# A transformer block on one core: another order of the pipeline, with the half-array products together and the feed-forward in one step

## The chip, the cores and the metric

The kernel runs on one core of one Trainium2 chip. The metric is the device time of one execution in microseconds (us); lower is better. The kernel before has a median of 379.27 us over three runs (377.38 to 379.43).

## What is computed

The inputs are 16 sequences of 128 tokens of width 128 and 16 contexts of 120 tokens of width 96, all in float32. A gated cross-attention (one head of width 128) is added to x; then a gated stack of two layers follows. Each layer is a windowed attention with 8 heads of width 64 and a gated feed-forward with hidden width 341.

```
x = x + tanh(g_xattn) * xattn(layernorm(x), ctx)
x = x + tanh(g_ffn) * stack(layernorm(x))
layer(x):                         # 16 x 128 x 128
    q, k, v = split(shift(x) @ wqkv)          # 128 -> 3 * 512
    q, k = rotary(l2norm(q) * qs), rotary(l2norm(k) * ks)
    o = softmax(mask(8 * q k^T)) v            # 8 heads of 64
    x = x + o @ wo
    h = layernorm(shift(x)) @ w1 + b1         # 128 -> 2 * 341
    a, g = split(h)
    return x + (a * gelu(g)) @ w2 + b2
```

## The kernel before, in words

Everything stays on the chip. An *item* is one sequence in one layer: 32 items, items 0 to 15 for layer 0, 16 to 31 for layer 1. Four items make a *group*, for which the cross-attention (groups 0 to 3) and the feed-forward (groups 0 to 7) are done together, 512 tokens wide.

Each engine has its own program, one function `step(n, at, on)` called for n = -18 or so to 31 by `pipeline` (line 236). `at(d)` is item n + d, so the offset d says how far ahead of step n an operation works. Within a step the operations stand in an order written out by hand, and an engine never passes over a waiting instruction; engines wait for each other by semaphores. So the order inside a step and the offsets d are the whole plan. `x_at(n, early)` places cross-attention work of group g in step 4g - early, and `in_step(n, late)` places feed-forward work of group G in step 4G + late.

What one item passes, with its engine and line: `project_q`, `project_k`, `project_v` (PE, 409, a full-array product, 512 wide); `squares` (ACT, 842) and `turns` (DVE, 1150 and 1153) read q and k from their banks; `squared` (DVE, 1161), `clamped` (POOL, 356), `lengths` (ACT, 846 and 851: 1/length into `rr`), `rotate` and `unit_k` (POOL, 344, 351); `rows_T` (PE, 644: 16 half-array transposes) and `rows_out` (ACT, 937); `scores_` (PE, 671, half-array); `maxima_` (DVE, 1169) and `weights` (ACT, 923), each in two halves; `inverse` (DVE, 1176) and `normalise` (POOL, 337); `weights_T` (PE, 644, half-array) and `weights_out` (ACT, 928); `v_rows` (ACT, 942); `attend` (PE, 696: the product with v, half-array) and `heads_out` (ACT, 933); `out_proj` (PE, 703) and `attn_residual` (DVE, 1183). A group's feed-forward is `tokens_of_h` (PE, 717), `h_statistics` (DVE), `h_rstd` (ACT, 946 and 950), `rstd_rows` (PE), `h_scaled` (DVE, 1198), `hidden` (PE, 584 and 585; three chunks), `chunk` (ACT, 963: Gelu, with a table load ahead and one behind it), `gate` (DVE, 1208), `back` (PE, 619) and `update` (DVE, 1216). In the cross-attention `norm_out`, `results`, `exps`, `values_out` and others run on ACT, `stats_out`, `stack_in`, `residual`, `maxima`, `sums` on DVE, and `x_scores`, `values`, `probs_T`, `out_T` on PE.

PSUM has eight banks, named QB, KB, FB, TQ, TK, SA, SB, OB (line 176). Before, q and k take QB and KB; rows_T writes TQ and TK, and v takes TQ after it; scores and weights_T share SA and SB; attend and out_proj share OB; hidden uses TQ/TK for chunks 0 and 2 and QB/KB for chunk 1, so feed-forward work stands between the operations of steps 4G + 6 and 4G + 7. FB serves the transposes of a whole group and `back`.

The last two groups are done in a tail (`tail_step`): group 6's feed-forward beside the last two items, and group 7's behind them.

## Time and profile before

| | |
|---|---|
| median of three runs | 379.27 us (377.38 to 379.43) |
| profiled execution | 376.6 us, its span 374.8 us |
| busy: PE, ACT, DVE, POOL | 350.3 (93%), 309.1 (82%), 293.6 (78%), 207.6 (55%) us |
| mean granted clock of TensorE | 0.986 |
| chain that ended last | PE 60%, DVE 15%, ACT 10% |

PE is TensorE's products, PEld its weight loads, ACT ScalarE, DVE VectorE, POOL GpSimd. Busy time is a mean over stretches with different limits, so the timeline of each engine and the busy time by stretch matter more than these shares. The duration of an instruction includes its latency: the next one on the same engine often starts about 0.1 us (PE: more) before it ends, so the cost of an instruction in a dense row is the distance from its start to the next start.

### The profile page before, as it was taken

The page shows a single profiled execution, that of the slowest core. Times are in us where ns is not written, and L with a number is a line of the kernel's source. Part 1 is how long each engine was busy: PE and PEld are TensorE (multiplying, and loading weights), DVE is VectorE, ACT ScalarE, POOL GpSimd, SP SyncE. Part 2 cuts the span into 40 slices and gives each one's busy share as a digit, 9 for nine tenths or more (in the row PEclk, how much of TensorE's full clock was granted, in tenths as well). Part 3 has the DMA queues.
Part 4 walks back from the last instruction along what each step waited for, and adds up shares of the span by engine and source line. Part 5 has one row for each costly group of instructions (what it writes and reads, how often), then busy time and mean ns, then how long its engine had stood idle before and what let it go on. Part 6 is the DMA issues. An engine that isn't in the chain of part 4 may idle for free.

```text
span 374.8 us, 9057 instructions
## 1 busy us (share of the span) xinstructions
PE 350.3 (93%) x3038; PEld 233.7 (62%) x3038; DVE 293.6 (78%) x1172; ACT 309.1 (82%) x910; POOL 207.6 (55%) x222
## 2 busy tenths in 40 slices
PE   6987798998996999999999999999999998998976
PEld 6774475676764556655765576657665766575554
DVE  3767998998997669986998699869986998594343
ACT  3467689999995899998999899989998998799531
POOL 1666757677663447664776377637763776163000
PEclk9899999999997999999999999999999999999999
DMA  7900000000000000000000000000000000000001
GB/s 239 347 22 1 2 1 3 3 1 2 2 3 0 2 0 3 2 1 2 3 2 0 3 1 3 2 3 0 2 3 0 3 2 3 28 2 3 29 2 56
DMA packets 2547, 7.31 MB, mean 19 GB/s; under 512 B 413, under 2 KB 653, under 8 KB 2501
## 3 DMA queue, kind: packets, MB, share of 16 engines
q1 hardware_dynamic: 1701, 4.41, 3.5%
q10 hardware_dynamic: 720, 1.99, 1.6%
q8 instruction: 25, 0.41, 0.4%
q0 software_dynamic: 80, 0.33, 0.3%
q14 instruction: 21, 0.17, 0.2%
HBM read 5.68 MB, written 1.05 MB: 18 GB/s over the span
## 4 chain that ended last, share of the span: by engine, by line
PE 60%; DVE 15%; ACT 10%; issue 3%; DVEq 0%; ACTq 0%
PE ps L409 16%; PE ps L671 7%; PE ps L644 7%; PE ps L703 6%; PE ps L696 6%; PE ps L584 5%; ACT pp L923 4%; PE ps L585 4%; PE ps L619 4%; DVE pp L1169 3%; DVE cs L1150 2%; DVE sn L1153 2%; DVE ss L1161 1%; PE ps L636 1%; ACT sqr L842 1%
## 5 line engine op out<-in xcount | busy, mean ns | idle before, releaser
L409 PE MATMUL ps<-wqkv_raw,xs 128*128 128x512 f32 x192 | 100.3, 623 | 2.8 <-DVE sn L1153 2.7
L923 ACT ACTIVATE pp<-pp,nm 128x128 f32<-128x128 f32 x256 | 99.0, 394 | 0.1
L344 POOL TENSOR_TENSOR cs<-cs,sn 128x512 f32<-128x512 f32 x64 | 81.5, 1275 | 7.8 <-DVE sn L1153 7.3
L337 POOL TENSOR_TENSOR pp<-pp,pri 128x512 f32<-128x512 f32 x64 | 66.3, 1040 | 18.5 <-DVE pri L1176 17.8
L1169 DVE CUSTOM_DVE_ANT_0 pp<-ps,tb,rr 128x128 f32<-128x128 f32 x256 | 74.4, 347 | 0.5
L356 POOL TENSOR_SCALAR ssc<-ss 128x16 f32<-128x16 f32 x32 | 7.8, 244 | 92.9 <-DVE ss L1161 92.9
L1150 DVE TENSOR_TENSOR cs<-ps,ctab 128x512 f32<-128x512 f32 x64 | 43.8, 685 | 9.6 <-ACT sqr L842 9.4
L923 ACT ACTIVATION_READ_ACCUMULATOR pp<-pp,nm 128x1 f32 x256 | 49.5, 193 | 0.0
L409 PEld LDWEIGHTS ps<-wqkv_raw,xs 128*128 128x128 f32 x192 | 31.0, 189 | 28.0 <-issue 23.3
L671 PEld LDWEIGHTS ps<-rT 64*128 64x128 f32 x512 | 32.0, 191 | 23.1 <-issue 23.1
L1161 DVE TENSOR_REDUCE ss<-sqr 128x16 f32<-128x1024 f32 x32 | 38.5, 1204 | 9.8 <-ACT sqr L842 9.8
L1153 DVE TENSOR_TENSOR sn<-ps,stab 128x512 f32<-128x512 f32 x64 | 43.5, 680 | 0.0
L842 ACT ACTIVATE sqr<-ps 128x512 f32<-128x512 f32 x64 | 37.7, 589 | 4.0 <-PE ps L409 3.7
L671 PE MATMUL ps<-rT 64*128 64x128 f32 x512 | 38.1, 289 | 0.9 <-ACT pT L928 0.9
L703 PEld LDWEIGHTS ps<-oT,wo_raw 128*128 128x128 f32 x256 | 32.1, 191 | 10.7 <-issue 5.3
L937 ACT ACTIVATE rT<-ps 128x1024 f32<-128x1024 f32 x32 | 32.4, 1013 | 5.2 <-PE ps L644 5.2
L928 ACT ACTIVATE pT<-ps 128x1024 f32<-128x1024 f32 x32 | 32.4, 1014 | 4.6 <-PE ps L644 4.6
L703 PE MATMUL ps<-oT,wo_raw 128*128 128x128 f32 x256 | 34.9, 279 | 1.3 <-ACT oT L933 1.0
L696 PE MATMUL ps<-pT,vv 128*64 128x128 f32 x512 | 35.8, 283 | 0.1
L351 POOL TENSOR_TENSOR cs<-cs,rr 128x512 f32<-128x512 f32 x32 | 33.4, 1042 | 4.2 <-ACT rr L851 2.0
L1208 DVE SCALAR_TENSOR_TENSOR uu<-ps,b_all,gl 128x512 f32<-128x512 f32 (+1 forms) x24 | 17.9, 749 | 19.0 <-ACT gl L963 18.9
L696 PEld LDWEIGHTS ps<-pT,vv 128*64 128x64 f32 x512 | 28.0, 139 | 3.4 <-issue 0.9
(140 smaller groups left out, 569.8 us busy)
## 6 DMA issues: line engine op xcount, KB each, us to landing
wqkv_raw<-in_wqkv_dram SPq DMA_DIRECT2D x2, 768.0 KB, 15.4
out_dram<-shared SPq DMA_DIRECT2D x4, 256.0 KB, 2.3
w_raw<-in_w_dram ACTq DMA_DIRECT2D x1, 682.0 KB, 8.6
xt<-in_x_dram SPq DMA_DIRECT2D x2, 256.0 KB, 6.7
wo_raw<-in_wo_dram ACTq DMA_DIRECT2D x1, 512.0 KB, 10.9
xt<-in_x_dram SPq DMA_DIRECT2D x1, 512.0 KB, 12.1
w_raw<-in_w_dram ACTq DMA_DIRECT2D x1, 384.0 KB, 14.2
ct<-in_ctx_dram SPq DMA_DIRECT2D x2, 180.0 KB, 7.8
```

What stands on the lines that cost most here:

```text
L337: T(pp[m.j][:, a, :, :], pp[m.j][:, a, :, :], pri[m.j][:, a * 4:a * 4 + 4].unsqueeze(2).to_broadcast([128, PAIRS, 128]), ALU.mult).then_in ...
L344: T(cs[m.j][:, part], cs[m.j][:, part], sn[m.j][:, part], ALU.add).then_inc((aq_done, ak_done)[s], 1)
L409: mm(ps[:, bank, :], xs[:, m.b, 0:N], wqkv_raw[:, m.layer, part * INNER:(part + 1) * INNER], start=True, stop=True).then_inc((q_ps, k_ps, ...
L671: last = mm(ps[:, SA + a, c * 128:(c + 1) * 128], rT[m.j][r, c, :], rT[m.j][r, PAIRS + c, :], start=True, stop=True)
L696: last = mm(ps[a * 64:a * 64 + 64, OB, c * 128:(c + 1) * 128], vv[m.j][:, h * DH:(h + 1) * DH], pT[m.j][:, a * PAIRS + c, :], start=True, ...
L703: last = mm(ps[:, OB, Y], wo_raw[:, m.layer, c, :], oT[m.j][:, c, :], start=(c == 0), stop=(c == PAIRS - 1))
L842: A(sqr[m.j][:, s * INNER:(s + 1) * INNER], ps[:, s, :], ACT.Square).then_inc((sqq_done, sqk_done)[s], 1)
L923: A(pp[m.j][:, a, c, :], pp[m.j][:, a, c, :], ACT.Exp, bias=nm[m.j][:, a * 4 + c:a * 4 + c + 1], scale=-1.0, accum_out=psum_[m.j][:, a * 4 ...
L1150: V.tensor_tensor(heads(cs[m.j], s), ps[:, QB + s, :].rearrange("p (h d) -> p h d", d=DH), ctab[:, m.layer, s, :].unsqueeze(1).to_broadcas ...
L1153: V.tensor_tensor(sn[m.j][:, part].rearrange("p (h u e) -> p h u e", u=2, e=32), turned, stab[:, m.layer, s, :].rearrange("p (u e) -> p u ...
L1161: V.tensor_reduce(ss[m.j][:], sqr[m.j][:].rearrange("p (h d) -> p h d", d=DH), AX.X, ALU.add).then_inc(sq_sum, 1)
L1169: last = V.tensor_tensor_reduce(out=pp[m.j][:, a, c, :], in0=ps[:, SA + a, c * 128:(c + 1) * 128], in1=msk[:], scale=rr[m.j][:, h:h + 1], ...
```

## The change

It is one other order for all four engines, with the bank use and the waits that go with it.

- TensorE: weights_T(n), scores(n+2), rows_T(n+3) and attend(n-1) stand together at the head of a step; then v(n), q(n+5), k(n+5), out_proj(n-1); all three hidden chunks and all three back chunks of a group at the end of step 4G + 7. Before: attend(n), q(n+5), out_proj(n), weights_T(n+1), k(n+5), v(n+2), scores(n+3), rows_T(n+4), with the feed-forward spread over steps 4G + 6 and 4G + 7.
- Banks: rows_T goes to QB/KB, weights_T to TQ/TK ahead of v; SA/SB keep scores alone and take hidden chunk 1; chunk 2 takes QB/KB.
- attend, out_proj, v and the feed-forward come one step later, so the pipeline has one step more (to `ITEMS + 1`), and the tail begins one step later.
- ScalarE, VectorE and GpSimd have new orders within their steps; `rr` has four buffers instead of two. GpSimd works one or two steps further ahead in name (unit_k(n+4) for unit_k(n+2)).

The core of the diff (the removed lines of the four step functions stand in the kernel above):

```diff
+        rr = [sb(f"rr{k}", [N, 2 * HEADS]) for k in range(4)]
-        HA, HG = (TQ, QB, TQ), (TK, KB, TK)
-        TA, TG, TF = (TQ, QB, SA), (TK, KB, SB), (OB, FB)
+        HA, HG = (TQ, SA, QB), (TK, SB, KB)
+        TA, TG, TF = (SA, QB, TQ), (SB, KB, TK), (OB, FB)
...
@@ gpsimd @@
             def step(n, at, on):
...
+                if on(4):
+                    clamped(at(4))
+                if on(1):
+                    normalise(at(1), 0)
+                    normalise(at(1), 1)
+                if on(4):
+                    unit_k(at(4))
+                if on(5):
+                    rotate(at(5), 0)
+                    rotate(at(5), 1)
...
-            def project_q(m, n):
+            def project_q(m):
...
-                if m.i > 0:
+                if m.i > 1:
+                    pe.wait_ge(rT_ready, m.i - 1)
+                elif m.i > 0:
                     pe.wait_ge(tq_done, m.i)
-                if (G := group_at(n, 7)) is not None:
-                    pe.wait_ge(u_ready[1], G + 1)
                 qkv(m, 0, QB)
...
-            def project_v(m, n):
-                pe.wait_ge(rT_ready, min(m.i + 2, ITEMS))
...
+            def project_v(m):
+                pe.wait_ge(pt_ready, m.i + 1)
                 qkv(m, 2, TQ)
...
             def out_T(g):
...
-                if g == NG - 1:
-                    pe.wait_ge(hn_ready, 1)
...
+            def rows_T(m):
+
+                pe.wait_ge(tq_done, min(m.i + 2, ITEMS))
+                pe.wait_ge(tk_done, min(m.i + 2, ITEMS))
                 pe.wait_ge(aq_done, m.i + 1)
                 pe.wait_ge(mk_done, m.i + 1)
-                row_tiles(lambda c: cs[m.j][:, c * 128:(c + 1) * 128], TQ, rT_ps)
+                row_tiles(lambda c: cs[m.j][:, c * 128:(c + 1) * 128], QB, rT_ps)
...
             def scores_(m):
...
-                if m.i >= 2:
-                    pe.wait_ge(pt_ready, m.i - 1)
-                elif m.i > 0:
+                if m.i > 0:
                     pe.wait_ge(nm_done[0], m.i)
                     pe.wait_ge(nm_done[1], m.i)
...
             def weights_T(m):
...
+                if m.i > 0:
+                    pe.wait_ge(v_ready, m.i)
                 pe.wait_ge(pn_ready[0], m.i + 1)
                 pe.wait_ge(pn_ready[1], m.i + 1)
-                row_tiles(lambda c: pp[m.j][:, c // PAIRS, c % PAIRS, :], SA, pt_ps)
+                row_tiles(lambda c: pp[m.j][:, c // PAIRS, c % PAIRS, :], TQ, pt_ps)
...
             def final_T(g):
 
                 pe.wait_ge(f_upd, 2 * (NG + g) + 4)
-                if g < NG - 1:
-                    pe.wait_ge(hn_ready, NG + g + 2)
...
@@ tensor @@
             def step(n, at, on):
+                G = in_step(n, 5, GROUPS - 1)
+                if on(0):
+                    weights_T(at(0))
+                if on(2):
+                    scores_(at(2))
+                if on(3):
+                    rows_T(at(3))
+                if on(-1):
+                    attend(at(-1))
                 if (g := x_at(n, 8)) is not None:
                     mixed(g)
...
+                if on(0):
+                    project_v(at(0))
+                if G is not None and G > 0:
+                    tokens_of_h(G)
+                if (H := in_step(n, 6, GROUPS - 1)) is not None:
+                    rstd_rows(H)
                 if on(5):
+                    project_q(at(5))
                 if (g := x_at(n, 10)) is not None:
                     x_scores(g)
                 if (g := x_at(n, 11)) is not None:
                     values(g)
...
+                if n == -1:
                     last_weights()
                 if on(5):
+                    project_k(at(5))
+                if on(-1):
+                    out_proj(at(-1))
...
                 if (g := x_at(n, 7)) is not None:
                     out_T(g)
+                if G == 0:
+                    tokens_of_h(G)
+                if (G := in_step(n, 8)) is not None and G >= NG:
                     final_T(G - NG)
+                if (G := in_step(n, 7)) is not None:
+                    hidden(G, 0, n)
+                    hidden(G, 1, n)
+                    hidden(G, 2, n)
+                    back(G, 0)
                     back(G, 1)
+                    back(G, 2)
...
@@ scalar @@
             def step(n, at, on):
...
                 if on(0):
                     weights_out(at(0))
                 if on(1):
+                    weights(at(1), 1)
                 if on(3):
                     rows_out(at(3))
...
+                if on(-1):
+                    heads_out(at(-1))
+                if on(0):
+                    v_rows(at(0))
+                if on(4):
+                    lengths(at(4))
+                if on(5):
+                    squares(at(5), 0)
...
                 if (g := x_at(n, 10)) is not None:
                     exps(g)
...
+                if on(5):
+                    squares(at(5), 1)
+                if (g := x_at(n, 7)) is not None:
+                    results(g)
+                if (g := x_at(n, 8)) is not None:
+                    norm_out(g)
...
+                if on(2):
+                    weights(at(2), 0)
                 if (G := in_step(n, 5, GROUPS - 1)) is not None:
                     h_rstd(G)
+                if (G := in_step(n, 7)) is not None:
+                    nc.scalar.preload_act_table_set("gelu_and_others")
+                    chunk(G, 0)
+                    chunk(G, 1)
+                    chunk(G, 2)
+                    nc.scalar.preload_act_table_set("natural_log_exp_and_others")
...
@@ vector @@
             def step(n, at, on):
+                G, H = in_step(n, 5, GROUPS - 1), in_step(n, 6, GROUPS - 1)
+                if (F := in_step(n, 8)) is not None:
+                    update(F)
...
+                if (g := x_at(n, 7)) is not None:
+                    stack_in(g)
+                if on(1):
+                    inverse(at(1), 0)
...
+                if on(2):
+                    maxima_(at(2), 0)
+                if on(1):
+                    inverse(at(1), 1)
+                if on(2):
+                    maxima_(at(2), 1)
+                if (g := x_at(n, 8)) is not None:
+                    residual(g)
+                if (g := x_at(n, 10)) is not None:
+                    maxima(g)
...
                 if on(5):
                     turns(at(5), 0)
...
                 if (g := x_at(n, 8)) is not None:
                     stats_out(g)
...
+                if on(5):
+                    turns(at(5), 1)
+                if G == 0:
+                    h_statistics(G)
+                if on(-1):
+                    attn_residual(at(-1))
                 if on(5):
                     squared(at(5))
...
+                if (F := in_step(n, 7)) is not None:
+                    gate(F, 0)
+                    gate(F, 1)
+                    gate(F, 2)
```

In the tail, step `ITEMS - 1` has weights_T(31), attend(30), the value product of chunk 0 of group 6, v(31), out_proj(30), the gate product of chunk 0 and the value product of chunk 1; step `ITEMS` has attend(31) and the rest in the order of before.

## Rows read from the trace of the kernel before

**Rows 1.** Stretch, us, busy (instructions) of PE, PEld, DVE, ACT, POOL; PEclk, DMA, GB/s.
```profile
35.29:123.40 88.11, 78.05 (x750) 54.67 (x748) 80.28 (x317) 75.15 (x238) 56.78 (x60) 0.96 0.01 2
123.40:313.42 190.02, 188.74 (x1697) 119.46 (x1695) 158.92 (x608) 174.73 (x515) 115.42 (x120) 1.00 0.01 2
313.42:350.32 36.90, 35.13 (x312) 22.24 (x310) 23.63 (x106) 31.28 (x94) 16.63 (x16) 1.00 0.04 16
350.32:374.80 24.48, 19.07 (x117) 13.15 (x116) 10.07 (x24) 9.06 (x12) 0.00 (x0) 1.00 0.06 22
```

**Rows 2.** Busy time in one group of the steady stretch, the same columns.
```profile
249.62:287.31 37.69, 37.66 (x341) 23.79 (x338) 31.96 (x124) 34.92 (x103) 23.27 (x25) 1.00 0.01 2
```

**Rows 3.** Timeline of PE in one step: start us, us, engine, line, op, out<-in, xcount.
```profile
261.01 0.71 PE L644 MATMUL ps<-pk_,pp 64*128 64x64 f32 x16
261.65 1.98 PE L409 MATMUL ps<-wqkv_raw,xs 128*128 128x512 f32 x4
263.56 1.16 PE L671 MATMUL ps<-rT 64*128 64x128 f32 x16
...
265.15 1.09 PE L696 MATMUL ps<-pT,vv 128*64 128x128 f32 x16
```

**Rows 4.** Timeline of ACT in one step, from heads_out to the next rows_out.
```profile
259.05 0.58 ACT L933 ACTIVATE oT<-ps 128x512 f32<-128x512 f32 x1
259.53 0.40 ACT L923 ACTIVATE pp<-pp,nm 128x128 f32<-128x128 f32 x1
...
261.07 0.58 ACT L842 ACTIVATE sqr<-ps 128x512 f32<-128x512 f32 x1
261.55 0.21 ACT L846 ACTIVATE lns<-ssc 128x16 f32<-128x16 f32 x1
...
262.00 1.01 ACT L928 ACTIVATE pT<-ps 128x1024 f32<-128x1024 f32 x1
262.91 0.59 ACT L842 ACTIVATE sqr<-ps 128x512 f32<-128x512 f32 x1
263.67 0.60 ACT L942 ACTIVATE vv<-ps 128x512 f32<-128x512 f32 x1 [0.17 <-PE ps L409]
264.16 0.39 ACT L923 ACTIVATE pp<-pp,nm 128x128 f32<-128x128 f32 x1
...
265.70 0.29 ACT L946 ACTIVATE lnh<-hmv,epst 128x4 f32<-128x4 f32 x1
...
266.13 1.01 ACT L937 ACTIVATE rT<-ps 128x1024 f32<-128x1024 f32 x1
```

**Rows 5.** Timeline in a feed-forward: hidden's products, table load, Gelu, gate.
```profile
274.89 1.02 PE L584 MATMUL ps<-hn,w1g 128*128 128x512 f32 x2
275.75 1.02 PE L585 MATMUL ps<-hn,w1g 128*128 128x512 f32 x2
...
277.43 1.28 ACT L1010 ACT_TABLE_LOAD   x1
278.72 0.69 ACT L963 ACTIVATE gl<-ps,b_all 128x512 f32<-128x512 f32 x1
...
281.08 0.75 DVE L1208 SCALAR_TENSOR_TENSOR uu<-ps,b_all,gl 128x512 f32<-128x512 f32 x1 [0.89 <-ACT gl L963]
```

**Rows 6.** Timeline in the fill: turns, stats_out, squared on DVE; the bias products on PE.
```profile
38.56 0.68 DVE L1150 TENSOR_TENSOR cs<-ps,ctab 128x512 f32<-128x512 f32 x1
...
39.77 0.29 DVE L1127 BATCH_NORM_STATS2 bst<-xt 128x6 f32<-128x128 f32 x1
...
40.97 1.19 DVE L1161 TENSOR_REDUCE ss<-sqr 128x16 f32<-128x1024 f32 x1
...
49.62 2.46 PE L540 MATMUL ps<-sm,w_raw 128*128 128x1 f32 x24
```

**Rows 7.** Timeline of PE at the hole in the fill: out_T(3) and the scores behind it.
```profile
117.75 1.08 PE L529 MATMUL ps<-pk_,shared 128*128 128x128 f32 x4 [3.60 <-DVE hn L1198]
118.77 2.08 PE L671 MATMUL ps<-rT 64*128 64x128 f32 x16
```

More of the change, by code:

```diff
@@ L373, in step @@
                     normed(3)
-                if on(3):
-                    clamped(at(3))
-                if on(0):
-                    normalise(at(0), 1)
-                    normalise(at(0), 0)
-                if on(3):
-                    rotate(at(3), 0)
-                    rotate(at(3), 1)
-            pipeline(step, -11, ITEMS + 4)
+                if on(4):
[8 more added lines that the diff above has]
+                    rotate(at(5), 1)
+            pipeline(step, -13, ITEMS)
         @block.tensor
@@ L820, in tail_step @@
                         tail_back(G + 1, c)
-            pipeline(step, -13, ITEMS - 2, before={-5: constants_out, B - 5: lambda: pe.wait_ge(ld_wqkv[1], 16)})
-            pipeline(tail_step, ITEMS - 2, ITEMS)
+            pipeline(step, -13, ITEMS - 1, before={-5: constants_out, B - 5: lambda: pe.wait_ge(ld_wqkv[1], 16)})
+            pipeline(tail_step, ITEMS - 1, ITEMS + 1)
         @block.scalar
@@ L847, in lengths @@
                 act.wait_ge(ln_done, m.i + 1)
-                if m.i >= 2:
-                    act.wait_ge(nm_done[0], m.i - 1)
-                    act.wait_ge(nm_done[1], m.i - 1)
-                A(rr[m.j][:], lns[m.j][:], ACT.Exp, scale=-0.5, bias=backt[:]).then_inc(r_ready, 1)
+                if m.i >= 4:
+                    act.wait_ge(nm_done[0], m.i - 3)
+                    act.wait_ge(nm_done[1], m.i - 3)
+                A(rr[m.k][:], lns[m.j][:], ACT.Exp, scale=-0.5, bias=backt[:]).then_inc(r_ready, 1)
             def norms(g):
@@ L965, in step @@
             def step(n, at, on):
+                if (g := {-15: 0, -11: 1, -9: 2, -6: 3}.get(n)) is not None:
+                    norms(g)
                 if on(0):
                     weights_out(at(0))
-                if (G := in_step(n, 7)) is not None:
-                    chunk(G, 1)
-                if (g := x_at(n, 8)) is not None:
-                    probs_out(g)
-                if (G := in_step(n, 7)) is not None:
-                    chunk(G, 2)
-                    nc.scalar.preload_act_table_set("natural_log_exp_and_others")
-                if (g := x_at(n, 11)) is not None:
-                    context_affine(g)
-                if n == -7:
-                    w1_out(1)
-                if on(4):
-                    squares(at(4), 1)
-                if on(1):
-                    v_rows(at(1))
-                if on(1):
-                    weights(at(1), 0)
-                if (g := x_at(n, 6)) is not None:
-                    results(g)
-                if (g := x_at(n, 7)) is not None:
-                    norm_out(g)
-                if (G := in_step(n, 5, GROUPS - 1)) is not None:
-                    h_rstd(G)
-                if (g := x_at(n, 11)) is not None:
-                    queries_out(g)
-                if (g := {-15: 0, -11: 1, -9: 2, -6: 3}.get(n)) is not None:
-                    norms(g)
+                if on(1):
+                    weights(at(1), 1)
                 if on(3):
@@ L998, in step @@
                     tokens_out(g)
+                if on(-1):
+                    heads_out(at(-1))
                 if on(0):
-                    heads_out(at(0))
-                if on(2):
-                    weights(at(2), 1)
+                    v_rows(at(0))
[3 more added lines that the diff above has]
+                    squares(at(5), 0)
                 if (g := x_at(n, 11)) is not None:
                     values_out(g)
-                if on(5):
-                    squares(at(5), 0)
-                if on(4):
-                    lengths(at(4))
-                if (G := in_step(n, 6)) is not None:
-                    nc.scalar.preload_act_table_set("gelu_and_others")
-                    chunk(G, 0)
                 if (g := x_at(n, 10)) is not None:
```

179 lines of the change are left out of this document (57 added, 122 removed).

## Prediction, made before the changed kernel was run

> **What bounds the kernel now.** I read first the stretches: I cut the span at four instructions that both orders have, the first product for q of item 1, of item 11 and of item 31, and the product with v of item 31 [rows 1]. The reader sees a fill of 88.1 us, a steady stretch of 190.0 us for twenty items, a drain of 36.9 and an end of 24.5. Then one group of four items in the steady stretch [rows 2]: TensorE is busy 37.66 of 37.69 us at full clock, ScalarE 34.92, VectorE 31.96, GpSimd 23.3. The steady stretch is bound by TensorE, but ScalarE is only 8% behind it, so an order that gains on TensorE soon meets ScalarE. In the fill nobody is full (PE 78, DVE 80, ACT 75 of 88 us): it is bound by chains from engine to engine, and it holds a hole of 3.60 us in which out_T(3) waits for hn, after which the clock is at its lower level for a while [rows 1, 7].
>
> Next the cost of a turn between tile shapes, on the timeline of PE [rows 3]: the products for k and v, four passes between two half-array groups, advance 1.91 us, while passes of the same shape inside a run of full-array products advance 0.43 each (two passes 0.86, [rows 5]), 1.72 for four. So the two edges cost about 0.20 us a step. Last ScalarE's own step [rows 4], from start to start: heads_out 0.48, a half of weights 1.54, squares 0.48, lengths 0.45, weights_out 0.91, squares 0.48, v_rows 0.49, weights 1.54; rows_out has weights_out's shape, 0.91. That sums to 7.28 us, and h_rstd adds 0.43 once in a group.
>
> **Grouping the half-array products.** weights_T, scores, rows_T and attend now stand together, so the two edges around k and v go. That is 0.20 a step, 0.8 a group: TensorE would need 36.9 us for a group. The Trainium skill (TensorEngine Tiling (Array Packing), Key Properties) says that changing the tiling mode drains TensorE; by that rule alone the sum would be 32 steps of 0.20 us less, about 6 us. The row shows such an edge too, but I put the gain at 0, since from here on TensorE isn't what a step waits for.
>
> **The bank pair QB/KB becomes a loop.** rows_T moves from TQ to QB/KB. So rows_T(n+3) waits for the turns of item n+4 on VectorE, and project_q(n+5) waits for rows_out(n+3) on ScalarE, in the same step. Queued behind project_q on TensorE are k, out_proj, the feed-forward and the next weights_T. Call T the end of rows_out. Times after T: q runs from 0.05, its two passes with a stretched first load 0.96, so k from 1.01, and is visible at about 2.07 (a pass pair takes 1.02 to its end). ScalarE issues heads_out (at T - 0.09), v_rows, lengths, squares of q at 1.33, and could square k at 1.81, but k is only there at 2.07: a wait of 0.26. Then weights from 2.55, weights_out 4.09, weights 5.00, rows_out 6.54 to 7.54. TensorE has out_proj from 1.87, weights_T done at 3.6, so ScalarE doesn't wait there. VectorE: turns 1.95 to 4.4, residual and squared to 6.2, maxima of the next item by T + 1.1 of the next step; it has 0.9 us to spare. GpSimd's clamp, two normalise, unit_k and two rotate fit with a microsecond or more. So an ordinary step takes **7.54 us on ScalarE**, whatever TensorE could do. The fourfold rr only lifts a wait of lengths that is early anyway.
>
> **The feed-forward in one step.** Behind out_proj the six hidden pairs run from 2.73 to 7.89 after T, at 0.86 each [rows 5]. ScalarE ends weights at 4.1, loads the table (1.28), and runs chunk 0 at 5.49, chunk 1 at 6.37, chunk 2 when its products are there, 8.09 to 8.78; the last gate takes 0.75 and ends at 9.56. back 0 and 1 fill TensorE to 9.61, so back 2 comes just in time and weights_T ends at 11.3. Only then can ScalarE go on: weights_out, weights, rows_out end at 14.92. A group is 3 x 7.54 + 0.43 + 14.92 = **37.97 us against 37.69**. ScalarE's idle time beside hidden and back can't be used, since the next project_q hangs on rows_out. For q(11) to q(31), five groups, that gives 189.9 against 190.0 [rows 1]; before has one group longer, by the wait of final_T for hn, which the change drops. The bounds: 185 if TensorE's 36.9 held, 193 if each ordinary step lost another 0.2 us. I take 189.9.
>
> **The fill.** Up to q(1) the queues carry the same sequence. From there the new loop puts cross-attention work, which stands between its links, on the path. From q(1) to q(2): k(0) is squared at 35.1, turns 1.2 (two of 0.6, [rows 6]), squared 1.2, the clamp about 0.5, lengths 0.45, and only behind it squares of q(1), at 39.1; before, these squares stood ahead of lengths. Then turns 1.2, stats_out 1.2 [rows 6] between the two turns, turns 1.2, so rows_T(0) at 42.9, rows_out to 44.7, q(2) at 44.75; before, 41.9. In the same way q(3) at 51.4 (values delays k(2)); q(4) at 60.3 (exps waits for maxima, which waits for x_scores behind q, and both halves of weights stand ahead of rows_out); q(5) at 70.9 (the bias products, 2.46 us [rows 6], ahead of k(4)). From q(5) the steps are 7.54 us plus ScalarE's cross-attention work of that step plus a wait of 0.3 to 2 us where it goes ScalarE to VectorE and back inside the step (norm_out behind stats_out, results behind out_T, exps behind maxima): 10.6, 10.4, 9.9, 8.0, 10.4 and 10.6, so q(11) at **130.7 against 123.40: +7.3 us**. The hole and the slow clock before it are gone in this sum. The bounds: below, ScalarE's busy 75.2 us of the stretch [rows 1] plus ten waits of 0.26, that is 77.8 in place of 88.1, a gain of 10; above, all the waits half as long again, a loss of 11. I take +7.3, near the upper end, since the stretch of before isn't near ScalarE's own work either.
>
> **The drain.** From q(31) to attend(31): the feed-forward step and four more, each now with one more hand-over, since attend stands one step behind weights_T. From weights_T(27), 2.8 us behind q(31): 14.05, 6.4 (out_proj waits for heads_out, behind rows_out), 5.05, 5.3 and 6.0, in all 39.6 against 36.9 [rows 1]: **+2.7 us**; bounds 0 and +5. The end behind attend(31) has the same chain, with one product moved ahead of attend(31) that lay beside heads_out: 0, bounds -0.9 and +1. No DMA is moved; SP's stores follow the results and lie behind them. The waits dropped from final_T and out_T cost nothing, since the bank's reader now stands a step earlier; without that each would be a hole like that of [rows 7].
>
> **Sum.** +7.3 - 0.1 + 2.7 = +9.9 us. The profiled execution was 376.6 us with a span of 374.8, so it would read 386.5; the median of the runs shown is 379.27, 2.7 above it, and from that I predict 389 us.
>
> **Rivals.**
> *TensorE stays the bound, faster.* Place: project_q behind rows_out. If rows_out ends before v and q want the bank, the grouping counts: five groups less 0.8 us and less the 1.9 us that one group of before was longer (190.0 to 184.5), and in the fill the hole goes (3.6 us, and about 2.7 of the 5.65 us from there to q(11), which run at the lower clock [rows 1, 7]). That is -12 us, 367. It decides when ScalarE's step is below TensorE's 6.9; against it stand the 7.28 us of [rows 4], for it that before runs dense with ScalarE 8% behind.
> *It comes out even.* The loop holds, but the fill's waits overlap as well as in before, and the lost hole pays for the extra step: fill -1, drain +1.5, 380.
> *The fill is emptier than I count.* TensorE idles 2 us or more in several steps before q(5). After the hole of 3.60 us a half-array group of 1.16 us [rows 3] took 2.08 [rows 7]. Two or three such falls, at the 2.7 us above, add 6 to 8 us: 396. The Trainium skill (TensorE: Matmul & The Clock Gate, Part 1) says the clock is throttled by default and activity releases it. By that rule the trace agrees: the 2.08 us came right behind the idle stretch.
>
> **How the numbers follow.** Forecast 0.60, faster 0.13, even 0.15, emptier 0.12. Half a per cent, 1.9 us, is about what a measurement of this kernel can tell from no change. The forecast's own bounds, fill +2 to +11, steady -2 to +3 and drain 0 to +5, which won't all fall on one side, give 383 to 395. The range takes in the even case and most of the emptier one: 380 to 396. Faster gets its rival's 0.13; same 0.12 from the even case; slower the rest, 0.75.
>
> **What would show it.** In the new profile: ordinary steps of 7.5 us with ScalarE dense and TensorE idle some 0.5 us before the q product, released by rT; a period of 38.0 us a group; weights_out idle behind weights_T after the feed-forward; q(11) at about 130, attend(31) 39 to 40 us behind q(31). It is wrong if TensorE is still dense in the steady stretch, if the period is below 37.3, or if q(11) comes before 124.

## The result

The changed kernel is slower: the median of four runs is 397.04 us (391.11 to 398.2) against 378.32 us (376.88 to 379.43) of the kernel before beside it, a ratio of 1.0418 with an interval of 1.0266 to 1.0569. The same file timed again on another occasion (an experiment below) gave 392.89 us (391.41 to 397.89), ratio 1.0367, interval 1.0302 to 1.0432. The runs differ by up to 7 us, the longer ones at a lower granted clock of TensorE (spans of 389.3, 395.1, 395.3 and 396.4 us at 0.978, 0.961, 0.961 and 0.957), and the ratios leave out those in a slower state (two here, one in the second timing), so that they are not the quotients of the medians. So stretches of one execution are compared below, and not only totals.

The forecast was 389 us and the range 380 to 396: the direction was right, the first median stands 1 us above the range and the second inside it.

### The profile page after: what moved, and what is told of

The parts are those of the page before. It is cut to its first block, busy times and chain, and to the rows that moved or that the text cites. A ratio compares the mean times of both kernels' runs of the same rounds, so it can differ in the third digit from the quotient of the medians.

```text
span 389.3 us, 8968 instructions
## 1 busy us (share of the span) xinstructions
PE 347.1 (89%) x3038; PEld 232.3 (60%) x3038; DVE 291.7 (75%) x1172; ACT 307.7 (79%) x910; POOL 208.3 (54%) x222
## 2 busy tenths in 40 slices
DMA packets 2546, 7.29 MB, mean 19 GB/s; under 512 B 413, under 2 KB 653, under 8 KB 2501
## 4 chain that ended last, share of the span: by engine, by line
PE 61%; ACT 22%; DVE 3%; issue 3%; POOL 1%
PE ps L411 19%; ACT pp L901 11%; PE ps L635 7%; PE ps L684 5%; PE ps L677 5%; PE ps L655 5%; PE ps L610 4%; PE ps L578 4%; PE ps L579 4%; ACT rT L915 4%; ACT pT L906 3%; ACT sqr L820 2%; PE ps L627 1%; PE ps L602 1%; PE ps L596 1%
## 5 line engine op out<-in xcount | busy, mean ns | idle before, releaser
L411 PE MATMUL ps<-wqkv_raw,xs 128*128 128x512 f32 x192 | 101.6, 633 | 12.7 <-ACT rT L915 10.8
L684 PEld LDWEIGHTS ps<-oT,wo_raw 128*128 128x128 f32 x256 | 33.3, 191 | 17.1 <-issue 12.9
L655 PE MATMUL ps<-rT 64*128 64x128 f32 x512 | 36.6, 284 | 0.0
L677 PE MATMUL ps<-pT,vv 128*64 128x128 f32 x512 | 35.0, 279 | 0.8 <-DVE xs L1159 0.7
L684 PE MATMUL ps<-oT,wo_raw 128*128 128x128 f32 x256 | 34.0, 276 | 1.8 <-ACT oT L911 1.8
L635 PE MATMUL ps<-pk_,cs 64*128 64x64 f32 x512 | 22.9, 230 | 9.4 <-issue 9.4
```

What stands on the lines that cost most here:

```text
L411: mm(ps[:, bank, :], xs[:, m.b, 0:N], wqkv_raw[:, m.layer, part * INNER:(part + 1) * INNER], start=True, stop=True).then_inc((q_ps, k_ps, ...
L635: last = tr(ps[:, bank + u, c * 64:c * 64 + 64], t(c)[r, :], idn[r, r])
L655: last = mm(ps[:, SA + a, c * 128:(c + 1) * 128], rT[m.j][r, c, :], rT[m.j][r, PAIRS + c, :], start=True, stop=True)
L677: last = mm(ps[a * 64:a * 64 + 64, OB, c * 128:(c + 1) * 128], vv[m.j][:, h * DH:(h + 1) * DH], pT[m.j][:, a * PAIRS + c, :], start=True, ...
L684: last = mm(ps[:, OB, Y], wo_raw[:, m.layer, c, :], oT[m.j][:, c, :], start=(c == 0), stop=(c == PAIRS - 1))
```

## The profile after

The page of the changed kernel: busy time of PE, and its granted clock in 40 slices.

```profile
span 389.3 us, 8968 instructions
PE 347.1 (89%) x3038; PEld 232.3 (60%) x3038; DVE 291.7 (75%) x1172; ACT 307.7 (79%) x910; POOL 208.3 (54%) x222
PEclk9899698899999999999999999999999999999999
```

The clock is low in the fifth slice (38.9 to 48.7 us) and lowered in the seventh and eighth, all early in the fill; before, the one low slice of the fill was that of the hole of [rows 7]. The four stretches of [rows 1], cut at the same instructions, busy time by stretch with the same columns:

```profile
35.48:134.03 98.55, 76.71 (x725) 52.96 (x723) 76.80 (x312) 75.14 (x236) 59.16 (x61) 0.93 0.01 1
134.03:324.88 190.85, 186.44 (x1694) 119.23 (x1695) 161.03 (x613) 172.90 (x517) 116.19 (x120) 1.00 0.01 3
324.88:364.86 39.98, 37.40 (x341) 24.38 (x339) 23.14 (x105) 31.79 (x96) 14.14 (x14) 1.00 0.02 8
364.86:389.30 24.44, 18.36 (x115) 12.93 (x114) 10.07 (x24) 8.95 (x12) 0.00 (x0) 1.00 0.06 22
```

Against [rows 1] the fill is 10.4 us longer (98.55 against 88.11), at a clock of 0.93 against 0.96; the steady stretch 0.8 us, the drain 3.1 us, the end nothing. The profiled execution (391.11 us) is 14.5 us over that of before, and 14.3 of it lie in these stretches, where the forecast's sum had 9.9.

One group of the steady stretch, to be laid beside [rows 2], and the product for q in one of its steps, from the timeline of PE:

```profile
190.36:228.43 38.07, 37.34 (x339) 23.77 (x338) 32.20 (x123) 34.49 (x103) 23.36 (x24) 1.00 0.01 2
```
```profile
217.82 1.95 PE L411 MATMUL ps<-wqkv_raw,xs 128*128 128x512 f32 x4 [0.41 <-ACT rT L915]
```

The period is 38.07 us (forecast 37.97). TensorE still reads 98% busy, and the wait for rT that the forecast named shows openly, with 0.41 us, in one step of four. The step of the feed-forward and an ordinary one, each from one product for q to the next, busy time by stretch, and the two waits of ScalarE that the forecast named, for k and behind the feed-forward for weights_T:

```profile
217.82:232.70 14.88, 14.84 (x97) 7.90 (x97) 11.79 (x43) 11.98 (x30) 6.90 (x8) 1.00 0.01 2
232.70:240.26 7.56, 7.56 (x82) 5.45 (x82) 5.99 (x24) 7.35 (x25) 5.17 (x6) 1.00 0.01 2
```
```profile
219.81 0.60 ACT L820 ACTIVATE sqr<-ps 128x512 f32<-128x512 f32 x1 [0.25 <-PE ps L411]
229.18 1.02 ACT L906 ACTIVATE pT<-ps 128x1024 f32<-128x1024 f32 x1 [1.34 <-PE ps L635]
```

In the ordinary step ScalarE is busy 7.35 of 7.56 us and TensorE reads 7.56. From such rows alone nobody could say which engine sets the pace; the experiments do.

The fill, on the timeline of PE (start, duration, in brackets the idle time and what ended it):

```profile
36.75 1.04 PE L411 MATMUL ps<-wqkv_raw,xs 128*128 128x512 f32 x2
40.02 1.07 PE L482 MATMUL ps<-shared,m_s 128*97 128x512 f32 x2 [2.23 <-ACT shared L854]
43.05 1.11 PE L635 MATMUL ps<-pk_,cs 64*128 64x64 f32 x16 [1.95 <-issue]
45.27 2.08 PE L411 MATMUL ps<-wqkv_raw,xs 128*128 128x512 f32 x2 [1.11 <-ACT rT L915]
...
59.88 0.71 PE L635 MATMUL ps<-pk_,cs 64*128 64x64 f32 x16 [2.36 <-issue]
60.53 0.66 PE L465 MATMUL ps<-pk_,shared 128*128 128x128 f32 x4
62.57 2.04 PE L411 MATMUL ps<-wqkv_raw,xs 128*128 128x512 f32 x2 [1.39 <-ACT rT L915]
```

TensorE is idle for 2.23, 1.95 and 1.11 us in a row, and then the pair of passes for q(2) takes 2.08 us where the pair at 36.75 took 1.04: twice as long. The same at q(4), 62.57. The granted clock in the same places, busy time by stretch:

```profile
38.00:42.00 4.00, 1.07 (x2) 0.24 (x2) 3.45 (x16) 2.32 (x6) 2.48 (x3) 0.95 0.00 0
42.00:46.00 4.00, 1.84 (x17) 1.46 (x18) 3.15 (x7) 2.32 (x6) 1.67 (x3) 0.50 0.00 0
46.00:50.00 4.00, 4.00 (x16) 2.43 (x14) 1.29 (x2) 1.49 (x3) 1.47 (x2) 0.70 0.00 0
62.00:66.00 4.00, 3.43 (x14) 2.31 (x14) 2.32 (x16) 2.41 (x6) 2.39 (x3) 0.57 0.01 2
66.00:70.00 4.00, 4.00 (x41) 3.24 (x42) 1.12 (x2) 1.28 (x6) 1.26 (x1) 0.86 0.02 4
70.00:74.00 4.00, 4.00 (x42) 3.41 (x38) 3.82 (x21) 4.00 (x16) 2.79 (x4) 0.71 0.00 0
```

0.50 is the lower of the two levels, 1.2 GHz. It was reached in 42 to 46 us, behind 1.07 us of products in 4 us; the engine then reads full (4.00 in 46 to 50 us, at a mean clock of 0.70), and products like the pair for q(2) above take twice as long.

## The experiments

Two things were open: whether the fill's excess over the forecast is the clock, and whether ScalarE's loop over QB/KB really holds the steady steps. In the diffs line numbers are left out. The table has what was read from each profiled execution on the timeline of PE: from q(1) to q(5), from q(5) to q(11), and a group, from one attend to the attend four steps on.

| kernel | q(1) to q(5) | q(5) to q(11) | group |
|---|---|---|---|
| forecast | 35.6 | 59.8 | 37.97 |
| changed | 38.88 | 59.67 | 38.07 |
| changed, again | 38.96 | 59.68 | 38.07 |
| 40 unread products | 36.36 | 59.69 | 38.08 |
| first 8 alone | 42.64 | 59.67 | 38.07 |
| 40, and 6 among the bias products | 38.18 | 59.73 | 38.09 |
| back split | 42.78 | 59.68 | 38.00 |
| 40, other order in the fill | 34.26 | 65.90 | 38.07 |

**1. Unread products where TensorE idles in the fill.** 40 products of 128 columns into a bank that is free there: 8 ahead of the context's queries, 8 and 10 ahead of two rows_T, 4, 4 and 6 ahead of three project_q. (Where an expectation says 44 or 36 of these, read 40 and 32.)

```
+ def warm(k):
+     for _ in range(k):
+         mm(ps[:, TQ, 0:128], ones[:], ones[:], start=True, stop=True)
...
+ warm({-3: 8, -1: 10}.get(n, 0))
  rows_T(at(3))
...
+ warm({-3: 4, -2: 4, -1: 6}.get(n, 0))
  project_q(at(5))
...
+ warm({-4: 8}.get(n, 0))
  queries(g)
```

> The changed kernel with unread products (44 in all, into bank TQ, which nobody uses then) put ahead of the waits of queries(2), rows_T and project_q in steps -4 to -1, so that TensorE isn't idle there. Theory A (the fill lost a part to the lower clock, which comes behind idle TensorE, on top of the longer chain): granted clock 1.00 between 36 and 80 us, q(11) at 129 to 131 in place of 134.0, span 384 to 387, and all runs within 1% of each other in place of 391 to 398. Theory C (the clock has no part, the chain alone is longer): span 389 or a little more, runs as spread as before.

Measured: 389.61 us (387.99 to 390.9), ratio 1.0289, interval 1.0238 to 1.034; four runs within 0.8%, where the changed kernel's spread by 1.8%. Busy time by stretch of this kernel, the same early windows and the one fall that is left:

```profile
38.00:42.00 4.00, 3.55 (x27) 2.89 (x25) 3.45 (x17) 2.14 (x6) 2.57 (x4) 1.00 0.00 0
42.00:46.00 4.00, 3.81 (x36) 2.92 (x35) 3.33 (x7) 2.50 (x6) 1.98 (x4) 1.00 0.02 4
46.00:50.00 4.00, 3.58 (x33) 2.52 (x32) 2.71 (x5) 2.92 (x5) 1.95 (x3) 1.00 0.00 0
62.00:66.00 4.00, 4.00 (x30) 2.87 (x27) 1.29 (x2) 1.03 (x2) 2.13 (x2) 0.83 0.01 2
66.00:70.00 4.00, 4.00 (x56) 3.57 (x56) 2.90 (x9) 3.53 (x13) 1.53 (x3) 0.74 0.00 0
```

More work on TensorE, and the kernel is shorter: the intervals of the two ratios overlap, but the nine runs with these products, in this experiment and in the last, are none above 390.9 us, and the eight of the changed kernel none below 391.11. Theory C falls. Theory A is right in its direction and in the spread, but not in its size: one fall is left in the fill, q(11) stands at 131.69 us and the span is 388.6. With the clock at 1.00, q(2), q(3) and q(4) stand 9.40, 16.14 and 25.16 us behind q(1); the forecast had 9.46, 16.1 and 25.0, the changed kernel 9.79, 18.07 and 27.09. So the links, the operations that lead from one q to the next, were counted right up to q(4), and what the forecast's sum lacks there is the clock. The whole fill is 96.05 us, so the products take 2.5 of its 3.1 us above the forecast away. The profiled execution gives 1.6 us back at the end (26.08 us at 0.93), where another fall stands.

**2. Lengths behind the squares of q.** The forecast put the late q(2) down to lengths ahead of these squares on ScalarE.

```
- if on(4):
-     lengths(at(4))
  if on(5):
      squares(at(5), 0)
+ if on(4):
+     lengths(at(4))
```

> The changed kernel with lengths behind the squares of q on ScalarE, as in the kernel before. Theory A: the squares of q(1) run at 36.6 in place of 38.7, so q(2) comes 1.5 to 2 us earlier; the fill is 2 us shorter, or more where a fall of the clock goes too; the steady period stays within 0.1 us a step of 38.07 a group. Rival: stats_out, not the squares, decides when the turns end, and nothing moves.

Measured: 395.71 us (393.08 to 396.82), ratio 1.045, interval 1.0398 to 1.0502. q(2) came 9.19 us behind q(1) in place of 9.79: 0.60 us, where theory A had 1.5 to 2. The squares of q(1) did move by 2.1 us (they start 1.06 us behind q(1), in the changed kernel 3.19), but the turns that read the same bank did not follow. Timeline of VectorE:

```profile
38.66 1.12 DVE L1097 SCALAR_TENSOR_TENSOR xt<-ps,xrt,xt 128x128 f32<-128x128 f32 x4
39.69 0.68 DVE L1126 TENSOR_TENSOR cs<-ps,ctab 128x512 f32<-128x512 f32 x1
```

They stand dense behind VectorE's own residual of the cross-attention, so the link is on the path for 0.60 us, and behind that VectorE holds it. The clock fell longer further on, the fill came to 102.04 us, and a group took 38.29. The gain expected of the whole kernel did not come.

**3. The feed-forward's last two products behind the next weights_T.**

```
+ if (F := in_step(n, 8)) is not None:
+     back(F, 1)
+     back(F, 2)
...
  back(G, 0)
- back(G, 1)
- back(G, 2)
```

> The changed kernel with back 1 and back 2 behind the next step's weights_T. Theory A (the steady stretch hangs on ScalarE, which stands idle from the end of the feed-forward until weights_T): weights_out starts 1.0 to 1.4 us earlier in each group, period 36.7 to 37.1 in place of 38.07, span 6 to 8 us shorter, 381 to 383. Theory B (TensorE's own work is the bound): the period stays at 38.0 or grows by 0.2, for the two tile edges more.

Measured: 394.83 us (394.61 to 399.1), ratio 1.0464, interval 1.0403 to 1.0525; a group 38.00 us. From attend to attend the four steps read 6.97, 7.83, 7.72 and 15.48 us, in the changed kernel 7.29, 7.83, 7.70 and 15.24: what one step gains the other gives back. The expected gain isn't there. The period is the one of theory B, but its reason, TensorE's own work, doesn't agree with experiment 4; that rows_T, which stands behind these products, passes the delay on to ScalarE is argued and was not tried by itself.

**4. ScalarE lighter, in the changed kernel and in the one before.** The weights' exponentials as one instruction for each half in place of four. Left out: the maxima and sums of three of each half's four heads (the first head's serve all).

```
- for c in range(PAIRS):
-     A(pp[m.j][:, a, c, :], pp[m.j][:, a, c, :], ACT.Exp, bias=nm[m.j][:, a * 4 + c:a * 4 + c + 1],
-       scale=-1.0, accum_out=psum_[m.j][:, a * 4 + c:a * 4 + c + 1]).then_inc(p_done[a], 1)
+ A(pp[m.j][:, a, :, :], pp[m.j][:, a, :, :], ACT.Exp, bias=nm[m.j][:, a * 4:a * 4 + 1],
+   scale=-1.0, accum_out=psum_[m.j][:, a * 4:a * 4 + 1]).then_inc(p_done[a], PAIRS)
```

> The changed kernel with the exponentials of weights done as one instruction for four heads in place of four, with the bias and the sum of the first head alone: the other heads' maxima and sums are left out. ScalarE's step falls by about 1.7 us to 5.6. Theory A: ordinary steps go from 7.5 to TensorE's 6.9, the period to about 36.7, and project_q no longer waits for rows_out. Theory B: the period stays at 38.07.

> The kernel before, with the weights' exponentials as one instruction for each half in place of four (the other heads' maxima and sums are left out), so that ScalarE has some 1.6 us less in each step. Theory A: the steady stretch of the kernel before is held by TensorE alone (37.66 us busy of 37.69 in its period), so the period stays at 37.4-37.7 and the steady stretch at 188.5-190; the same edit gave the changed kernel 36.74 us a period, and what is left between the two, 0.7-0.9 us, is the price of the tile edges that the grouping saves. Rival B: ScalarE holds the step before as well, and the period falls to 36.7-37.0, as in the changed kernel; the grouping then saves nothing.

Measured, one run each: 378.43 us (changed) and 375.39 us (before). A group, busy time by stretch, first of the changed kernel with the light weights, then of the kernel before with them:

```profile
260.42:297.16 36.74, 36.34 (x342) 23.88 (x338) 31.88 (x124) 29.22 (x56) 23.31 (x25) 1.00 0.00 1
```
```profile
250.31:287.54 37.23, 37.23 (x342) 23.86 (x339) 31.89 (x124) 29.45 (x55) 23.27 (x25) 1.00 0.01 2
```

The same edit takes 1.33 us from a group of the changed kernel, to the period that theory A had named, and 0.46 from one of the kernel before (37.69, [rows 2]). So the work of ScalarE holds the changed order; before, TensorE holds most, though not all: its row read full at 37.66 us and reads full again at 37.23, with the same products. The value for before lies between the two theories' ranges. With ScalarE out of the way the changed order is 0.49 us a group ahead, and TensorE's busy time 0.89 us less (36.34 against 37.23), where the forecast had counted 0.8 for the edges. The edges themselves can be read with ScalarE out of the way: four full-array passes and what follows them, on the timeline of PE, first before with the light weights (k and v, half-array products on both sides), then the changed kernel with them (q and k, full-array products on both sides):

```profile
254.78 1.98 PE L409 MATMUL ps<-wqkv_raw,xs 128*128 128x512 f32 x4
256.70 1.16 PE L671 MATMUL ps<-rT 64*128 64x128 f32 x16
```
```profile
269.81 1.88 PE L411 MATMUL ps<-wqkv_raw,xs 128*128 128x512 f32 x4
271.53 1.05 PE L684 MATMUL ps<-oT,wo_raw 128*128 128x128 f32 x8
```

They advance 1.92 and 1.72 us: 0.20 a step, as the forecast had it. The grouping does save this, and the changed kernel can't collect it.

**5. The order of ScalarE's step.** Three places for the second half of the weights: between pT and rT (changed kernel), behind rT, ahead of pT. Both runs stand on experiment 1.

```
  weights_out(at(0))
- weights(at(1), 1)
  rows_out(at(3))
+ weights(at(1), 1)
```

> The kernel with the unread products in the fill, and in ScalarE's step the copy of the turned rows (rT) ahead of the second half of the weights (four exponentials with their sums, 1.55 us in that kernel's trace) in place of behind it. Theory A: in the ordinary steps the projection of the queries stands behind that copy (its row shows 0.41 us of idle TensorE released by rT), so the copy that comes 1.5 us earlier takes that wait away; the ordinary step is then held by ScalarE's own work, and the period of four steps falls from 38.0 to 37.3-37.7, some 2 us over the steady stretch, and the fill's steps, which also end on rT, by some 0.5 us each where they wait for it. Rival B: ScalarE's sum alone holds the step, in whatever order: period 38.0 again, total within 1 us of the kernel with the unread products. Rival C: the weights that end 1 us later come late for the normalisation and the transposes of the next step: period over 38.3.

```
+ weights(at(1), 1)
  weights_out(at(0))
- weights(at(1), 1)
  rows_out(at(3))
```

> The kernel with the unread products, with ScalarE's second half of the weights one place earlier than in the changed kernel: ahead of the copy pT at the top of the step, in place of between pT and rT. The run with rT ahead of the weights gave 38.59 us for four steps (14.60 in the step of the feed-forward, where the changed kernel has 15.24, but 7.82, 8.35, 7.82 in the others against 7.29, 7.83, 7.70): the weights stay within the loop from rT over queries, squares, turns and transposes back to rT in both orders, and only change their place in it. Theory A: ahead of pT they stand outside that loop in the step of the feed-forward, in the 1.34 us in which ScalarE there waits for the transposed weights, and in the other steps ScalarE has no idle time to win, so its sum stays: 7.29, 7.83, 7.3-7.7 and 14.6-14.7, period 37.0-37.5, some 5 us less over the steady stretch than the 190.8 us of the kernel with the unread products. Rival B: pT, and with it the values' projection, comes 1.5 us later in each step and holds it: period 38.0 or more.

Measured: 394.06 us (391.79 to 395.12), ratio 1.0436, interval 1.0385 to 1.0487, and 394.14 us (393.33 to 395.3), ratio 1.0422, interval 1.0371 to 1.0474; a group 38.57 and 38.55 us. In both, theory A fell for the period. For the fill it held in the first: 93.61 us in its profiled execution, against 96.05 with the products alone; but the steady stretch, 194.40 us against 190.84, takes more than that back. The first gives the number of rival C, by another way than that rival named; the second is as rival B had it. From the timeline of PE, with rT first, then with the weights first:

```profile
266.44 2.84 PE L416 MATMUL ps<-wqkv_raw,xs 128*128 128x512 f32 x6
269.11 1.05 PE L689 MATMUL ps<-oT,wo_raw 128*128 128x128 f32 x8
270.10 0.71 PE L640 MATMUL ps<-pk_,pp 64*128 64x64 f32 x16
270.65 1.11 PE L660 MATMUL ps<-rT 64*128 64x128 f32 x16
272.58 0.71 PE L640 MATMUL ps<-pk_,cs 64*128 64x64 f32 x16 [0.83 <-issue]
```
```profile
284.39 1.09 PE L682 MATMUL ps<-pT,vv 128*64 128x128 f32 x16
286.44 1.12 PE L416 MATMUL ps<-wqkv_raw,xs 128*128 128x512 f32 x2 [0.96 <-ACT pT L914]
```

With rT first, the q product stands dense behind v (six passes in a row at 266.44), and TensorE waits 0.83 us at rows_T instead: the weights now stand ahead of the squares. The other half of the loop, on VectorE and ScalarE in the same run:

```profile
269.39 1.07 ACT L828 ACTIVATE sqr<-ps 128x512 f32<-128x512 f32 x2
```
```profile
270.00 0.69 DVE L1134 TENSOR_TENSOR cs<-ps,ctab 128x512 f32<-128x512 f32 x1 [0.56 <-ACT sqr L828]
270.61 0.68 DVE L1137 TENSOR_TENSOR sn<-ps,stab 128x512 f32<-128x512 f32 x1
271.20 0.68 DVE L1134 TENSOR_TENSOR cs<-ps,ctab 128x512 f32<-128x512 f32 x1
271.80 0.68 DVE L1137 TENSOR_TENSOR sn<-ps,stab 128x512 f32<-128x512 f32 x1
```

Squares, four turns to 272.48, rows_T at 272.58, rT, q, squares: the loop over QB/KB closes whichever way ScalarE turns. With the weights ahead of pT, v waits for pT instead (0.96 us). Of the three orders the changed kernel's own has the shortest group.

**6. The order of the fill**, on experiment 1: stats_out behind the second turn, the bias products behind k.

```
- if (g := x_at(n, 8)) is not None:
-     stats_out(g)
...
  turns(at(5), 1)
+ if (g := x_at(n, 8)) is not None:
+     stats_out(g)
...
- if n == -1:
-     last_weights()
  project_k(at(5))
+ if n == -1:
+     last_weights()
```

> The kernel with the unread products, with two orders of the fill changed: VectorE's statistics of the cross-attention's result stand behind the second turn of the step and not between the two, and the feed-forward's weights (bias products, 2.45 us for 24 of them on TensorE) behind the keys' projection and not ahead of it. Nothing of the steady stretch changes. Theory A: the fill's step is a chain through squares, turns, transposes and rT, so what stands between its links lengthens it link for link: the fill falls from 96.05 us to 92-94, the steady stretch stays at 190.8 within 0.5. Rival B: what is moved comes back elsewhere in the same step (the results of the cross-attention, which the next queries' projection needs, come later): the fill stays within 1 us of 96.

> The kernel with the unread products and both changes of order (the turned rows' copy ahead of the second half of the weights; statistics behind the second turn and bias products behind the keys). Theory A (both are links of their own chains): the gains add up, total 383-386 us at the clock of the kernel with the unread products; the kernel before stays ahead by 1.5-2.5%, since the fill is still longer than its 88.1 us and the drain stays at 40. Rival B (neither matters): 388-390. To come level with the kernel before it would need a fill of 90 and a period of 37.0.

Measured: 394.56 us (392.66 to 395.31), ratio 1.0432, interval 1.0386 to 1.0478; with rT first as well, 394.05 us (392.7 to 394.81), ratio 1.0423, interval 1.038 to 1.0465. To q(5) the gain is there, 34.26 us against 36.36; behind it 6.2 us are lost (65.90 against 59.69), and the fill is 100.16 us, outside what either theory named. Timeline of PE of the first of the two:

```profile
79.50 1.12 PE L416 MATMUL ps<-wqkv_raw,xs 128*128 128x512 f32 x2 [2.56 <-ACT pT L914]
81.95 2.07 PE L416 MATMUL ps<-wqkv_raw,xs 128*128 128x512 f32 x2 [1.32 <-ACT rT L923]
...
123.32 3.46 PE L416 MATMUL ps<-wqkv_raw,xs 128*128 128x512 f32 x4 [1.32 <-ACT rT L923]
```

The step that came earlier waits longer for pT (2.56 us, in experiment 1 0.64), and the clock falls there; it falls again at 123 us, where four passes take 3.46 us (in experiment 1 1.98). In the second run there is one fall behind q(5) (0.57 in 74 to 78 us) and the fill is 95.27 us, but its group of 38.58 us costs what experiment 5 shows. Theory A held for the links up to q(5) and for nothing behind them; for the two orders together both theories had named shorter times.

**7. How much filling it takes.** First the 8 products ahead of the context's queries alone (experiment 1 without the two calls marked below), and the changed kernel unaltered beside it; then all 40 with 6 more among the bias products.

```
- warm({-3: 8, -1: 10}.get(n, 0))
  rows_T(at(3))
...
- warm({-3: 4, -2: 4, -1: 6}.get(n, 0))
  project_q(at(5))
```

> The changed kernel with only the first 8 of the 44 unread products (ahead of the projection of the context's queries, where the changed kernel's TensorE is idle 2.23 and 1.95 us between 37.8 and 43.05 us); the other 36 are gone. Theory A (each idle place brings its own fall): the granted clock stays 1.00 in 38-50 us, where the changed kernel had 0.95, 0.50, 0.70, so that the third projection of queries after the start of the attention stands near 52 us and not at 53.55, and the falls at 62-74 us (0.57, 0.86, 0.71 in the changed kernel) come again; the fill lies between the 96.05 us with all products and the changed kernel's 98.55, near 97 to 98, and the total between 389.6 and 397.0. Rival B: one cause ahead of 38 us carries all the falls: with the first taken away none comes later, and the fill is 95 to 96.

> The changed kernel itself, unaltered, beside the one above on the same chip. Theory A: its steady stretch is 190.8 us again, its fill 98 to 103 with falls of the clock in it, and its total 391 to 398, above that of the kernel with the first products only by 1 to 4 us. Rival B: the spread of the changed kernel (391 to 398) had to do with that one chip: its total is within 1 us of 391 and that of the other kernel the same.

```
  last = mm(ps[0:m, OB, k:k + 1], w1_raw[...], lgb[...], start=True, stop=True)
+ warm(k % 2)
```

> The kernel with all 44 unread products, with 6 more between the feed-forward's bias products. In that kernel's profiled execution one fall of the clock was left in the fill (0.66 in 64-66 us, 0.50 in 66-68), right behind the 2.45 us of the bias products, which write a single column each; in the changed kernel a fall (0.72, 0.50 in 68-72) stands right behind them too. Theory A: TensorE counts as little used in them however full their rows look in the trace; with products of 128 columns among them the clock stays at 1.00 in 62-70 us, and the fill, then free of falls, is 94 to 95.5 us: the sum of the links that the prediction had put at 95.4. Rival B: the fall has another cause and comes again near 64 us: fill 96 to 97. In both the steady stretch stays at 190.8 and the total at 388 to 391.

Measured: first 8 alone 394.58 us (391.07 to 396.79), ratio 1.0416, interval 1.0336 to 1.0497; the changed kernel 392.89 us, as told above; with 46 products 389.6 us (389.55 to 390.59), ratio 1.0289, interval 1.0267 to 1.0311. Busy time by stretch with the first 8 alone:

```profile
42.00:46.00 4.00, 1.61 (x17) 1.18 (x18) 3.37 (x7) 2.51 (x6) 1.85 (x4) 0.71 0.00 0
46.00:50.00 4.00, 4.00 (x12) 2.55 (x11) 1.29 (x2) 1.19 (x2) 1.47 (x2) 0.50 0.02 4
62.00:66.00 4.00, 3.48 (x10) 1.96 (x10) 2.59 (x22) 2.67 (x9) 3.41 (x5) 0.50 0.03 6
66.00:70.00 4.00, 4.00 (x24) 4.00 (x22) 1.29 (x2) 0.87 (x2) 1.26 (x1) 0.50 0.00 0
70.00:74.00 4.00, 4.00 (x27) 2.50 (x29) 0.57 (x1) 1.20 (x5) 0.00 (x0) 0.50 0.00 0
```

Theory A had the second fall right and the first wrong: the one that was to vanish came some 2 us later, and the next lasted up to 74 us; its fill, 97 to 98 us, was 102.31. Rival B fell too. The unaltered kernel repeated its stretches (fill 98.64 us), but was not slower than the one with 8 products. That the 8 products lengthened the second fall is not shown: back split, which has none of them, reads 0.50 in every window from 62 to 74 us as well, and the runs with the 8 (391.07 to 396.79 us) lie where those of the unaltered kernel lie (391.41 to 397.89). What is shown is that filling only the first idle place gains nothing that can be measured. The 6 products among the bias products did not take away the fall behind them either (0.50 in 66 to 68 us of its profiled execution), and the fill is 97.90 us, above both theories; so the cause of this fall stays open, and the 2.45 us of one-column products can't be named for it. But the kernel with 46 products held 389.55 to 390.59 in five runs, three of them at a clock of 0.996.

## Why the prediction was right and wrong

**Right.** *The loop over QB/KB* sets the steady stretch: 38.07 us a group against 37.97, held by ScalarE's work, as the light weights show. The terms hold too, and not only their sum: from q to q the four steps read 14.88, 7.56, 7.99 and 7.65 us, forecast 14.92, 7.54, 7.97 (with h_rstd) and 7.54, and ScalarE's wait for k is 0.18 to 0.25 us in these steps, forecast 0.26. TensorE's gain from the grouping is real and not collected, so it was right to price it at nothing. *The drain* is +3.1 us against +2.7, *the end* -0.04 against 0. *The links of the fill*: 59.67 against 59.8 us from q(5) to q(11), each of the six steps within 0.7 us, and up to q(4) within 0.2 us where the clock stays at 1.00.

**Wrong, the term that was mis-sized:** the fill, +7.3 us forecast, +10.4 measured in the profiled execution. The sum assumed that with the hole of [rows 7] the slow clock would be gone too. It moved instead: the new order leaves TensorE idle for around 2 us several times before q(5), and these 35.6 us became 38.88. With the 40 products they are 36.36, and 2.5 of the 3.1 us that the fill missed by are gone; the other 0.6 stand with the one fall that is left, and are not settled. The forecast knew the mechanism, as the rival that is emptier than counted, and gave it 0.12; it should have been in the sum, since its own timetable had these idle places in it. In other executions it costs more: with the products removed in part, or back split, q(1) to q(5) read 42.64 and 42.78 us at a mean clock of 0.965 and 0.964. That the changed kernel's own runs of 397 to 398 us, at 0.957 to 0.961, hold the same longer fall is inferred from their clock; they have no trace. With 40 or 46 products the medians are 389.61 and 389.6; that this is so near the 389 of the forecast is in part luck, since it holds a longer fill, a longer steady stretch and, in the profiled execution of the first, 1.6 us of a fall at the end.

**Wrong, in smaller things:** the steady stretch was put at -0.1 and is +0.8: five groups 0.1 longer each, and the last, where the tail begins, 0.5 more (38.56 us from q(27) to q(31)). Squares behind lengths were to explain the late q(2), but only 0.60 us of it go with them (experiment 2). The median was put 2.7 us above the profiled execution, as before; it was 5.9 above it in the first timing and 1.5 in the second. The test "wrong if TensorE is still dense in the steady stretch" would have spoken against a forecast that held, since TensorE reads 98% busy there. And the kernel before isn't bound by TensorE alone: 0.46 us of its 37.69 went with a lighter ScalarE. The ways to win a group back that followed from the theory (rT earlier, back later, weights earlier) each failed; in the traces what one step or one wait gains another gives back. No version here that does the whole work beats the kernel before.

## What to carry to other kernels

Give the clock a term of its own when a new order makes TensorE wait in a stretch that is not full: look in the planned timetable for idle places of TensorE that follow each other, as those of 2.23 and 1.95 us here, and price the work behind them at the rows of the lower level. When two engines are within some per cent of each other, take work from one of them, even at the cost of the result, and see which period moves; the busy share can't tell it. And where a buffer pair is shared by writer and reader on four engines, count the loop around it both ways before moving one link.

## What the runs showed that was not expected

- Unread work made the kernel shorter: 40 products more, and the median 3.3 us below that of the changed kernel's second timing and 7.4 below the first, with a spread of 2.9 us in place of 6.5 and 7.1.
- A busy row of PE swallows short waits: [rows 2] reads 37.66 of 37.69 us, and with less work on ScalarE alone the same products read 37.23 of 37.23.
- The place and length of a fall change with small shifts: with 8 products in the first idle place the first fall came some 2 us later, and in two executions, one with these 8 and one with back split, the second fall held from 62 to 74 us, where in the changed kernel's trace the clock came back in between. The Trainium skill (TensorE: Matmul & The Clock Gate, Part 1) says that the activity watch runs free of the kernel, so that one kernel is slowed by different amounts in different runs. The runs here agree as far as the amounts go: one and the same changed kernel ran at mean clocks from 0.957 to 0.978, that is 391.11 to 398.2 us. Whether the watch runs free of the kernel, no run here can show.
